# Moving the eviction of the transposed row maxima from VectorE to ScalarE in two attentions

## The chip, the cores and the metric

One core of one Trainium2 chip runs the whole program. The metric is device time in microseconds (us) of one execution, the median over runs. Engine names as in the profile: PE is TensorE (PEld its weight loads), DVE is VectorE, ACT is ScalarE, POOL is GpSimd, SP is SyncE, which only issues DMAs here.

## The reference, cut to what matters

The model is a sandwich of two attentions and two feed-forward parts over x of shape (8, 512, 128), with 16 heads of width 8. The first attention is plain; the second is causal, with rotated positions and 4 key-value groups. Between them stands a mixture of 8 experts with top-2 routing.

```python
x = x + _layernorm(_L0_attn_ref(_layernorm(x), ...))   # attention 1: softmax(q k^T) v, 16 heads
x = x + _layernorm(_L0_ffn_ref(_layernorm(x), ...))    # router, 8 experts, top 2
x = x + _layernorm(_L1_attn_ref(_layernorm(x), ...))   # attention 2: causal, 4 kv groups
x = x + _layernorm(_L1_ffn_ref(_layernorm(x), ...))    # token mix, squared relu, gate
```

What the change touches is inside both softmaxes: each needs the maximum of every row of scores before the exponential.

## The kernel before, in words

The batch of 8 goes through each attention in steps b. In a steady step four things run beside one another: image b+2 is projected, b+1 is prepared, b is attended to, b-1 is finished. A step has 16 units u; in unit u PE works on head group g = u // 4 (four heads) and tile t = u % 4. The score matrix is computed twice: once with queries on the partitions (`score`, L527, eight units ahead), from which DVE takes row maxima (`maximum`, L689, two per unit), and once with keys on the partitions (`score_t`, L497), from which ACT takes exponentials (L629, four per unit, two per half unit). In attention 2 the mask is added by small matmuls (L507, L537), and the tiles shorten with t. `values` (L484) multiplies the exponentials of the unit before by V, between the two halves of a unit.

The maxima get into the second score matrix as two more rows of the contraction: 50 rows in L497 against 48 in L527. For that, DVE splits the negated maxima of a group into two bf16 terms (`split_max`, L700 and L704), PE transposes them into the shared PSUM bank PM (L440, four small transposes), an engine copies them to SBUF (`MT`, 8 partitions x 512, bf16), and SP sends MT with two DMAs (`load_max`, L865) into the operand of L497, which waits for them (`m_loaded`) at the first tile of each group.

PM is shared by many items, each with its unit of the step (`MISC`): m1 at unit 1, m2 at 5, m3 at 9, m0 (of the next image) at 13; transposes and projections stand at the other units. In attention 1 routing items stand at 1.5, 5.5 and 9.5, that is in the first half of the unit after, behind `values`. PE emits item u at the end of its unit u; it can write PM only when the item before has been read (`misc_free`). ACT reads its items (`evict`) at the end of its unit u, behind the four exponentials. DVE reads its items (`read_item`) in unit u+1, in front of that unit's first maximum. m0 to m3 are DVE's. In the first step (`OPENING_STEP`) no exponentials run, and DVE reads m0 only at the end of unit 15, behind all maxima of the step. At unit 13 of seven steps of attention 1 (and in the opening step) ACT also copies one expert's weights (`route_scalar`, L972, 128 x 1024) behind its items. There are 8 images x 4 groups x 2 attentions = 64 such copies.

All engines run their queues in order, with an order written out by hand; there is no planner.

Of the kernel before, what the change touches and what calls it, by code (L numbers as in the profile page):

```python
# [13 lines left out]
ACT = mybir.ActivationFunctionType  # L14
# [3 lines left out]
T = 512  # L18
# [4 lines left out]
HG = 4  # L23
NG = NH // HG
# [103 lines left out]
def build(nc, x_in, weights, rows, experts, params, rope, fill, causal, out):  # L128
# [6 lines left out]
    with ExitStack() as ctx:  # L135
# [199 lines left out]
        def attention(tag, causal, kv_heads, wq, wk, wv, wo, bias, q_scale, k_scale, roped, fills, clears,  # L335
# [248 lines left out]
            def scalar(act):  # L584
                def evict(b, u):
                    item = plan(b)[u]
                    if item not in ("xT", "q", "k", "v", "xoT") and item[0:2] != "zT":
                        return
                    misc_evict(act, b, u)
                    if item == "xT":  # L590
                        ins = nc.scalar.activation(XNT[:, b % 2, :], PM[:, :], ACT.Copy)
                    elif item in ("q", "k"):
                        k = int(item == "k")
                        n_out = KROWS if k else D
                        if b != FIRST_STEP:
                            act.wait_ge(S["split"], (b + 1) * 8 + 4 * (k + 1))
                        ins = nc.scalar.activation(QS[0:n_out, k, :], PM[0:n_out, :], ACT.Copy,  # L597
                                                   scale=k_scale if k else q_scale)
                    elif item == "v":
                        if b == -1:  # L600
                            act.wait_ge(cleared, clears)
                        ins = nc.scalar.activation(
                            VO[:, (b + 1) % 2, :, 0:kv_heads, 0:HD],
                            PM[:, :].rearrange("p (i h d) -> p i h d", i=NT, d=HD)[:, :, 0:kv_heads, :], ACT.Copy)
                    elif item[0:2] == "zT":
                        ins = nc.scalar.activation(ZRB, PM[:, :], ACT.Identity, bias=w("router_t"),
                                                   scale=w("router_s"))
                    else:
                        ins = nc.scalar.activation(XOT[:, :], PM[:, :], ACT.Copy)
                    ins.then_inc(S["misc_free"], 1)  # L610

                def drain_group(b, g, before_it):
                    act.wait_ge(S["pv_done"], b * UNITS + (g + 1) * NT)
                    if before_it is not None:
                        act.wait_ge(S["misc_full"], before_it)
                    nc.scalar.activation(OT[:, :], PV[:, :], ACT.Copy).then_inc(S["ot_ready"], 1)

                def unit(b, u):
                    st = stages(b)
                    g, t = divmod(u, NT)  # L620
                    for half in (0, 1):
                        if "attend" in st:
                            if half == 0 and (b or u >= 4):
                                act.wait_ge(S["pv_done"], b * UNITS + u - 3)
                            if half == 0 and b == 0 and u == 0 and ready is not None:
                                act.wait_ge(ready, 2)
                            for j in (1, 0):
                                act.wait_ge(S["b_full"], (b * UNITS + u) * HG + half * 2 + 2 - j)
                                nc.scalar.activation(P[:, u % 4, 2 * half + j, q0(t):T], ONE_B[j][:, q0(t):T],  # L629
                                                     ACT.Exp).then_inc(S["p_ready"], 1)  # L630

                        if half == 0 and "attend" in st and t == 0 and g > 0:
                            first = b == 0 and g == 1
                            drain_group(b, g - 1, None if first else
                                        misc_count(b, place(b, "oT3" if g == 1 else f"oT{g - 2}")))
                        if half == 0 and "finish" in st and u == 0:
                            drain_group(b - 1, NG - 1, misc_count(b, -1))
                        if half == 0 and u - 0.5 in plan(b):
                            evict(b, u - 0.5)
                    if u in plan(b):  # L640
                        evict(b, u)
                return unit, evict
# [39 lines left out]
            def vector(v):  # L682
# [49 lines left out]
                def read_item(b, u, part):  # L732

                    item = plan(b)[u]
                    if item[0:2] == "oT":
                        g = int(item[2])
                        if part == 0:
                            v.wait_ge(S["misc_full"], misc_count(b, u))
                        divide(b, b - 1 if g == NG - 1 else b, g, part)
                    elif item in ("m0", "m1", "m2", "m3") and part == 0:  # L740
                        v.wait_ge(S["misc_full"], misc_count(b, u))
                        g = int(item[1])
                        mb = b + 1 if item == "m0" else b
                        if (mb or g >= 2):

                            v.wait_ge(m_loaded[(g + 2) % NG], (mb + 1 if g >= 2 else mb) * 16 * M_DMAS)
                        nc.vector.tensor_copy(MT[:, g % 2, :], PMb[0:MAX_PARTS * HG, 0:T]).then_inc(S["misc_free"], 1)
                    elif item[0:2] == "lr" and part == 0:
                        v.wait_ge(S["misc_full"], misc_count(b, u))
                        n = int(item[2:])  # L750
                        if n:
                            v.wait_ge(r_pool, seen_count(n - 1))
                        nc.vector.tensor_tensor(
                            LG[:, :, :], PM[:, 0:NT * NE].rearrange("p (i e) -> p i e", e=NE),
                            row("router_b").unsqueeze(1).to_broadcast([128, NT, NE]), ALU.add
                        ).then_inc(S["misc_free"], 1)
                    elif item[0:2] == "lr":
                        v.wait_ge(S["misc_free"], misc_count(b, u))
                        n = int(item[2:])
                        for i in range(NT):  # L760
                            ins = nc.vector.max(TOPS[:, i, :], LG[:, i, :])
                        ins.then_inc(r_top, 1)
                        v.wait_ge(r_top, n * TOP_LINKS + 1)
                        for i in range(NT):
                            ins = nc.vector.max_index(INDEX[:, i, :], TOPS[:, i, :], LG[:, i, :])
                        ins.then_inc(r_top, 1)
                    elif item[0:4] == "rank" and part == 0:
                        v.wait_ge(S["misc_full"], misc_count(b, u))
                        n, at = int(item[4:]), NT * NE
                        if n:  # L770
                            v.wait_ge(r_slot, n * SLOT_LINKS)
                        ins = nc.vector.tensor_tensor(
                            RANK[:, :, :], PM[:, 0:at].rearrange("p (i e) -> p i e", e=NE),
                            row("ebase").unsqueeze(1).to_broadcast([128, NT, NE]), ALU.add)
                        if n == NB - 1:
                            ins = nc.vector.tensor_copy(COUNT[:, :], PM[:, at:at + NE])
                        ins.then_inc(S["misc_free"], 1)
                    elif item == "out" and part == 0:
                        v.wait_ge(S["misc_full"], misc_count(b, u))
                        pm = PM[:, :].rearrange("p (i d) -> p i d", i=NT)  # L780
                        if b != 1:
                            v.wait_ge(S["x_done"], b - 1)
                        if bias:
                            ins = nc.vector.tensor_tensor(
                                Y[:, :, :], pm, row(bias).unsqueeze(1).to_broadcast([128, NT, D]), ALU.add)
                        else:
                            ins = nc.vector.tensor_copy(Y[:, :, :], pm)
                        ins.then_inc(S["misc_free"], 1)
# [13 lines left out]
                def unit(b, u):  # L802
# [4 lines left out]
                    for i in range(NT):  # L807
# [11 lines left out]
                            split_max(b + 1, 0, i - 2)  # L819
                        if "finish" in st:  # L820
                            finish(b, u, i)
                    if b == OPENING_STEP and u == UNITS - 1:
                        read_item(b, place(b, "m0"), 0)
                    if "finish" in st and b >= LAST_STEP - 1 and u == 9:
                        add_output(v, b)
                return unit
# [968 lines left out]
```

## Time and profile before

| | us |
|---|---|
| median of 3 runs | 1156.0 (1154.29 to 1157.29) |
| the profiled execution, its own time | 1156.58 |
| its span, first to last instruction | 1154.8 |
| PE busy | 966.6 (84%) |
| DVE busy | 881.9 (76%) |
| ACT busy | 697.0 (60%) |
| POOL busy | 579.6 (50%) |

Attention 1 takes the stretch up to about 460 us, the experts up to about 700 us, attention 2 up to about 1080 us, with the last token mix partly beside it and partly behind it. Busy shares are means over all of these.

### The profile page before, as it was taken

How to read it: one execution, taken by the hardware profiler on the slowest of the kernel's cores; microseconds unless marked ns; L12 is line 12 of the kernel's file. 1: busy time of each engine (PE TensorE's matmuls, PEld its weight loads, DVE VectorE, ACT ScalarE, POOL GpSimd, SP SyncE). 2: the span in 40 equal slices, each digit the busy share in tenths (PEclk: the TensorE clock that was granted, in tenths of full speed). 3: DMA queues.
4: the chain of work that ended last, by engine and by line, in shares of the span. 5: the costliest groups of instructions: out<-in, count | busy, mean ns of one | idle time of the engine just before them, and what ended most of it. 6: DMA issues, size and time to landing. Idle time of an engine off the chain costs nothing.

```text
span 1154.8 us, 23160 instructions
## 1 busy us (share of the span) xinstructions
PE 966.6 (84%) x8129; PEld 469.8 (41%) x8129; DVE 881.9 (76%) x1977; ACT 697.0 (60%) x1415; POOL 579.6 (50%) x711
## 2 busy tenths in 40 slices
PE   1699999989899999429999865899989999998763
PEld 0123323323232332218887642445444444454442
DVE  4889989798978886337779876777777787678496
ACT  1278877677767787307777622755656556567641
POOL 1423446675848362542153755847668664311154
PEclk9899999899989998859999975988989889899886
DMA  7455362626344423216787642221121321200011
GB/s 207 102 156 162 130 193 97 200 98 184 119 157 133 143 86 126 85 59 194 249 260 229 202 140 64 69 57 56 53 59 40 86 61 29 78 3 3 1 28 46
DMA packets 86940, 128.30 MB, mean 111 GB/s; under 512 B 12324, under 2 KB 59684, under 8 KB 85796
## 3 DMA queue, kind: packets, MB, share of 16 engines
q1 hardware_dynamic: 82728, 118.42, 34.1%
q0 software_dynamic: 4096, 8.40, 2.4%
q8 instruction: 65, 1.06, 0.4%
q14 instruction: 51, 0.42, 0.1%
HBM read 64.13 MB, written 62.13 MB: 109 GB/s over the span
## 4 chain that ended last, share of the span: by engine, by line
PE 29%; DVE 10%; POOL 9%; issue 4%; ACT 3%; DMA 1%; SPq 0%; POOLq 0%; DVEq 0%; ACTq 0%
PE PV L484 5%; PE PS L1184 3%; PE PS L1186 3%; PE PS L1185 3%; PE PS L527 3%; DVE MX L689 3%; PE PS L497 2%; DVE stat L248 2%; PE PS L507 1%; POOL XN L277 1%; ACT arena L629 1%; PE PM L447 1%; POOL rstd L272 1%; PE PS L537 1%; PE PV L1195 1%
## 5 line engine op out<-in xcount | busy, mean ns | idle before, releaser
L689 DVE TENSOR_REDUCE MX<-PS 128x2 f32<-128x1024 f32 (+3 forms) x512 | 517.7, 1017 | 144.2 <-PE PS L537 81.7
L629 ACT ACTIVATE arena<-PS 128x512 f32<-128x512 f32 (+3 forms) x1024 | 476.6, 518 | 203.1 <-PE PS L507 110.9
L527 PE MATMUL PS<-ops 48*128 48x512 bf16 (+3 forms) x1024 | 312.0, 368 | 48.3 <-DVE MX L689 27.0
L497 PE MATMUL PS<-ops 50*128 50x512 bf16 (+3 forms) x1024 | 315.8, 362 | 32.8 <-DMA ops<-MT 16.6
L484 PE MATMUL PV<-arena,VO 128*32 128x512 f32 (+3 forms) x2048 | 252.7, 568 | 1.2 <-ACT arena L629 1.2
L527 PEld LDWEIGHTS PS<-ops 48*128 48x128 bf16 x1024 | 82.3, 96 | 278.8 <-issue 180.8
L269 POOL TENSOR_TENSOR ve<-mv,eps 128x4 f32<-128x4 f32 x56 | 15.0, 268 | 257.3 <-DVE mv L257 256.7
L497 PEld LDWEIGHTS PS<-ops 50*128 50x128 bf16 x1024 | 88.1, 94 | 114.2 <-ACT arena L629 70.2
L537 PE MATMUL PS<-W 64*128 64x64 bf16 x1024 | 109.2, 199 | 0.0
L507 PE MATMUL PS<-W 64*128 64x64 bf16 x1024 | 107.5, 196 | 0.0
L507 PEld LDWEIGHTS PS<-W 64*128 64x128 bf16 x1024 | 89.2, 100 | 18.9 <-issue 3.9
L1307 DVE TENSOR_TENSOR HL<-H,HH 128x512 fp32r<-128x512 f32 x92 | 70.5, 766 | 21.9 <-ACT HH L1251 20.3
L537 PEld LDWEIGHTS PS<-W 64*128 64x128 bf16 x1024 | 80.8, 101 | 12.1 <-issue 5.4
L1284 POOL TENSOR_TENSOR ZL<-ZF,ZH 128x512 fp32r<-128x512 f32 x23 | 30.2, 1314 | 86.8 <-ACT ZH L1265 79.0
L1060 POOL DMA_INDIRECT grouped_rows<-ZB,SLOT x64 | 63.3, 989 | 19.5 <-issue 18.0
L1247 ACT ACTIVATE H<-PS,PARAMS 128x512 f32<-128x512 f32 x92 | 61.0, 694 | 10.6 <-PE PS L1186 10.4
L272 POOL TENSOR_TENSOR rstd<-ve,minus_half 128x4 f32<-128x4 f32 x56 | 59.7, 1066 | 4.4
L484 PEld LDWEIGHTS PV<-arena,VO 128*32 128x32 f32 x2048 | 41.4, 111 | 46.5 <-issue 37.2
L396 POOL TENSOR_TENSOR SPL<-QS,zero 128x512 bf16<-128x512 f32 (+1 forms) x30 | 33.5, 1117 | 45.1 <-ACT QS L597 40.2
L1416 POOL DMA_INDIRECT YG<-grouped_rows,SLOT x48 | 46.3, 965 | 13.9 <-issue 13.9
L430 PE MATMUL PM<-XNT,W 128*128 128x512 f32 (+1 forms) x64 | 40.8, 723 | 7.6 <-DVE XO L727 5.2
L1016 POOL TENSOR_TENSOR GAP<-TOPS 128x4 f32<-128x4 f32 x8 | 1.6, 200 | 87.3 <-DVE SELS L961 87.3
(176 smaller groups left out, 1605.5 us busy)
## 6 DMA issues: line engine op xcount, KB each, us to landing
WB<-expert_weights SPq DMA_DIRECT2D x46, 512.0 KB, 5.0
grouped_rows<-RT SPq DMA_DIRECT2D x80, 256.0 KB, 2.7
ops<-scratch_q SPq DMA_DIRECT2D x64, 192.0 KB, 3.8
expert_weights<-WST SPq DMA_DIRECT2D x8, 1024.0 KB, 7.0
scratch_q<-SPL SPq DMA_DIRECT2D x16, 384.0 KB, 2.6
ops<-scratch_k SPq DMA_DIRECT2D x32, 192.0 KB, 4.2
ZTK<-grouped_rows SPq DMA_DIRECT2D x23, 256.0 KB, 4.5
grouped_rows<-YOUT SPq DMA_DIRECT2D x23, 256.0 KB, 4.1
```

What stands on the lines that cost most here:

```text
L272: pool.tensor_tensor(rstd[:, slot, :], ve[:, slot, :], minus_half[:, :].to_broadcast([128, NT]), ALU.pow).then_inc(chain, 1)
L484: m = pe.matmul(PV[32 * j:32 * j + 32, q0(t):T], VO[:, b % 2, t, kv, :], P[:, u % 4, j, q0(t):T], start=(t == 0), stop=(t == NT - 1))
L497: return pe.matmul(ONE_B[j][:, q0(t):T], KO[r, b % 2, keys_at(h), t * 128:(t + 1) * 128], QO[r, b % 2, h // 2, q0(t):T], start=True, stop= ...
L507: return pe.matmul(ONE_B[j][:, first:first + TILE_ROWS], CAUSAL[r, 1, piece, :], CAUSAL[r, 0, piece, at:at + TILE_ROWS], start=False, stop ...
L527: return pe.matmul(PAIR_A[j // 2][:, at:at + keys(i)], QO[r, b % 2, h // 2, i * 128:(i + 1) * 128], KO[r, b % 2, keys_at(h), 0:keys(i)], s ...
L537: return pe.matmul(PAIR_A[j // 2][:, first:first + TILE_ROWS], CAUSAL[r, 2, piece, :], CAUSAL[r, 0, piece, at:at + TILE_ROWS], start=False ...
L629: nc.scalar.activation(P[:, u % 4, 2 * half + j, q0(t):T], ONE_B[j][:, q0(t):T], ACT.Exp).then_inc(S["p_ready"], 1)
L689: nc.vector.tensor_reduce(MX[:, b % 2, g, i, :].rearrange("p (r k) -> p r k", r=2)[:, :, j // 2], PAIR_A[j // 2].rearrange("p (r s) -> p r ...
L1060: pool.indirect_dma_start(RS, bass.IndirectOffsetOnAxis(ap=SLOT[:, n, k, i:i + 1], axis=0), ZB[:, n % 3, i, :], None).then_inc(r_scattered ...
L1247: nc.scalar.activation(H[:, k, :], hidden_bank(k), ACT.Gelu, bias=bias1(n, k)).then_inc(e_h, 1)
L1307: nc.vector.tensor_tensor(HL[:, n % 2, k, :], H[:, k, :], HH[:, n % 2, k, :].bitcast(F32), ALU.subtract).then_inc(e_hl, 1)
L1416: pool.indirect_dma_start(fetched(n)[:, k, i, :], None, RS, bass.IndirectOffsetOnAxis(ap=SLOT[:, n, k, i:i + 1], axis=0)).then_inc(c_in[n ...
```

## The change

ACT takes over the copy of m0 to m3 from PM into MT. It does it where it reads its other items, at the end of unit u, behind the unit's four exponentials and ahead of the next unit's; DVE did it in unit u+1 between two maxima. The waits go with it: for the transposes and for the loads that last read that half of MT. The special read of m0 at the end of the opening step on DVE goes; ACT reads it at unit 15 like any item.

```diff
             def scalar(act):
                 def evict(b, u):
                     item = plan(b)[u]
-                    if item not in ("xT", "q", "k", "v", "xoT") and item[0:2] != "zT":
+                    if item not in ("xT", "q", "k", "v", "xoT", "m0", "m1", "m2", "m3") and item[0:2] != "zT":
                         return
                     misc_evict(act, b, u)
-                    if item == "xT":
+                    if item[0] == "m":
+                        g = int(item[1])
+                        mb = b + 1 if item == "m0" else b
+                        if mb or g >= 2:
+                            act.wait_ge(m_loaded[(g + 2) % NG], (mb + 1 if g >= 2 else mb) * 16 * M_DMAS)
+                        ins = nc.scalar.activation(MT[:, g % 2, :], PMb[0:MAX_PARTS * HG, 0:T], ACT.Copy)
+                    elif item == "xT":
...
-                    elif item in ("m0", "m1", "m2", "m3") and part == 0:
-                        v.wait_ge(S["misc_full"], misc_count(b, u))
-                        g = int(item[1])
-                        mb = b + 1 if item == "m0" else b
-                        if (mb or g >= 2):
-
-                            v.wait_ge(m_loaded[(g + 2) % NG], (mb + 1 if g >= 2 else mb) * 16 * M_DMAS)
-                        nc.vector.tensor_copy(MT[:, g % 2, :], PMb[0:MAX_PARTS * HG, 0:T]).then_inc(S["misc_free"], 1)
...
-                    if b == OPENING_STEP and u == UNITS - 1:
-                        read_item(b, place(b, "m0"), 0)
```

## Rows read from the trace of the kernel before

**Rows 1.** The groups by line and shape: busy us, mean ns, idle before.
```profile
L629 ACT ACTIVATE arena<-PS 128x512 f32<-128x512 f32 x640 | 348.1, 599 | 104.1 <-PE PS L497 82.4 <-PE PS L507 17.9
L629 ACT ACTIVATE arena<-PS 128x128 f32<-128x128 f32 x128 | 28.6, 273 | 25.6 <-PE PS L507 23.6 <-issue 1.8
L747 DVE COPY MT<-PM 8x512 bf16<-8x512 bf16 x64 | 25.7, 402 | 0.0
```

**Rows 2.** The timeline around m2 of image 0, attention 1: start, length, instructions, idle before.
```profile
70.53 2.22 ACT L629 ACTIVATE arena<-PS 128x512 f32<-128x512 f32 x4 [0.36 <-PE PS L497]
...
73.44 2.22 ACT L629 ACTIVATE arena<-PS 128x512 f32<-128x512 f32 x4 [0.69 <-PE PS L497]
...
70.61 0.39 PE L440 MATMUL PM<-ident_b,MS 128*8 128x128 bf16 x4
...
72.99 0.39 PE L497 MATMUL PS<-ops 50*128 50x512 bf16 x1
...
71.93 0.40 DVE L747 COPY MT<-PM 8x512 bf16<-8x512 bf16 x1
...
73.70 2.36 DVE L689 TENSOR_REDUCE MX<-PS 128x2 f32<-128x1024 f32 x2 [0.24 <-PE PS L527]
```

**Rows 3.** The timeline of ACT around m2 of image 4, attention 2.
```profile
872.53 1.70 ACT L629 ACTIVATE arena<-PS 128x384 f32<-128x384 f32 x4 [0.55 <-PE PS L507]
874.92 0.66 ACT L629 ACTIVATE arena<-PS 128x256 f32<-128x256 f32 x2 [0.69 <-PE PS L507]
```

**Rows 4.** The timeline of the opening step's end, attention 1.
```profile
47.65 0.39 PE L440 MATMUL PM<-ident_b,MS 128*8 128x128 bf16 x4
...
49.46 0.40 DVE L747 COPY MT<-PM 8x512 bf16<-8x512 bf16 x1
...
52.57 0.61 PE L497 MATMUL PS<-ops 50*128 50x512 bf16 x2 [3.64 <-DMA ops<-MT]
...
53.21 0.60 ACT L629 ACTIVATE arena<-PS 128x512 f32<-128x512 f32 x1 [7.73 <-PE PS L497]
```

**Rows 5.** The timeline of the opening step's end, attention 2.
```profile
710.04 0.59 PE L440 MATMUL PM<-ident_b,MS 128*8 128x128 bf16 x4
...
710.67 0.41 DVE L747 COPY MT<-PM 8x512 bf16<-8x512 bf16 x1
...
713.70 0.61 PE L497 MATMUL PS<-ops 50*128 50x512 bf16 x1 [2.53 <-DMA ops<-MT]
```

**Rows 6.** The timeline of ACT around m0 at unit 13 of step 0.
```profile
95.49 1.06 ACT L972 ACTIVATE WST<-WS 128x1024 fp32r<-128x1024 f32 x1
96.44 2.16 ACT L629 ACTIVATE arena<-PS 128x512 f32<-128x512 f32 x4
99.00 1.09 ACT L629 ACTIVATE arena<-PS 128x512 f32<-128x512 f32 x2 [0.40 <-PE PS L497]
```

**Rows 7.** The timeline of DVE, SP and PE towards the border of steps 1 and 2.
```profile
144.64 0.40 DVE L747 COPY MT<-PM 8x512 bf16<-8x512 bf16 x1
...
148.30 1.34 SPq L865 DMA_DIRECT2D ops<-MT  x2
...
151.01 0.39 PE L497 MATMUL PS<-ops 50*128 50x512 bf16 x2 [1.70 <-DMA ops<-MT]
```

**Rows 8.** PE's waits: total, times, longest; 54:460 us first, then 700:1080 us.
```profile
PE PS L497 <- DMA ops<-MT: 7.5, 5, 1.7
PE PS L527 <- DVE MX L689: 5.4, 13, 1.0
...
PE PS L527 <- DVE MX L689: 14.3, 10, 6.1
PE PS L497 <- ACT arena L629: 9.9, 18, 3.8
```

**Rows 9.** Busy us by engine, granted clock, DMA: steps 2 and 3 of attention 1.
```profile
154.10:206.70 52.60, 48.87 (x332) 16.29 (x330) 46.61 (x96) 40.43 (x77) 27.66 (x41) 0.99 0.45 138
206.70:263.30 56.60, 53.13 (x332) 16.75 (x330) 47.35 (x99) 40.45 (x77) 36.66 (x50) 0.89 0.46 143
```

## The prediction

> **What bounds the kernel now.** I read the groups by line and shape first, for the price of the moved copy on either engine [rows 1]; then the timeline around ordinary copies, for what stands beside them [rows 2, 3]; then the places where PE really waits for the maxima, which are the two opening steps and some step borders [rows 4, 5, 7]; then PE's waits as a list [rows 8].
>
> In the attentions PE, ACT and DVE run as one loop. The reader is to see it in rows 2: ACT works off four exponentials in 2.22 us, two for the second half of unit 5 and two for the first half of unit 6; behind the first two PE runs the values; behind the values the next half unit's scores (72.99), and from these come ACT's next exponentials (73.44). ACT stood idle 0.69 before them. So the loop is exponentials, values, scores, exponentials; the two exponentials of the first half lie beside the values and have room. DVE has its copy at 71.93, then a maximum, then waits 0.24 for PE at 73.70: it is close behind PE, but it is PE that it waits for. From 54 to 460 us PE waits 5.4 us for a maximum altogether, from 700 to 1080 us 14.3, of which one wait at attention 2's opening is 6.1 [rows 8].
>
> **Part 1, DVE loses 64 copies.** Each is 0.402 us, 25.7 in all, and DVE never stood idle in front of one [rows 1]: the waits that move with the copy were always over. What it is worth is not 25.7. Where DVE waits for PE soon after the copy, as in rows 2, the next maxima start up to 0.4 earlier and the waiting grows by as much. It would pay where PE waits for a maximum just behind a copy; following the timeline from each of the 64 copies until DVE has been idle 0.4 in total, I found PE waiting for DVE only at two places in attention 1, where the longest such wait is 1.0 [rows 8], and at none in attention 2. I take 0. From below the bound is all PE waits for maxima without that opening, 5.4 + 14.3 - 6.1 = 13.6 us of gain [rows 8].
>
> **Part 2, ACT gains 64 copies: price.** No row shows ACT copying 8 x 512 bf16. The nearest rows are the exponentials, also PSUM to SBUF: 0.599 for 512 columns, 0.273 for 128 [rows 1], so the columns set the length, and I take 0.60. Ends: 0.27, if few partitions or bf16 make it cheap, and 1.06, the longest copy in rows 6 (1024 columns). In a queue the price is smaller, since neighbours overlap: two exponentials take 1.09 [rows 6], so one more costs 0.49 (0.16 and 0.95 for the ends).
>
> **Part 3, ordinary units: is it covered?** ACT's new wait is for transposes that end at 71.00, while its second exponential of the half ends near 71.6 [rows 2], so it waits for nothing; and PE emits the transposes ahead of the scores which ACT would read next, so a late transpose would hold up ACT anyway. Queued behind the copy are the two exponentials of the next unit's first half, and PE's second-half scores wait for the banks that these empty. They end at 72.75 now (70.53 + 2.22) and at 73.24 then. PE wants the first of the two banks at 72.99, when the earlier exponential is over (about 72.75), and the second some 0.2 later (two such matmuls take 0.61 together [rows 4], one 0.39 [rows 2]), about when the later one ends. ACT is free again 0.2 before it got its next scores (0.69 - 0.49). Covered, with 0.2 to spare on ACT and little on the bank. Attention 2 shows the same 0.69 of idle time [rows 3] and shorter exponentials. Where a routing item follows in attention 1, PE has about 1 us more between values and scores. Price 0. If this cover is gone, all of 0.49 is paid: 64 x 0.49 = 31 us at most.
>
> **Part 4, units with an expert's weights.** At unit 13 of steps 0 to 6 of attention 1 ACT is full: two exponentials, the weights (1.06), then four exponentials with no idle time between [rows 6]. The copy pushes all of it by 0.49, and the loop with it; the 0.40 of idle time at 99.00 stands behind the next loop and gives nothing back. POOL, which reads the weights two units later, has time. At five of the borders PE then waits anyway for m0 of the next image (1.70 in the first, 7.5 in all five [rows 7, 8]): in SP's order m0's DMAs stand behind those of the split keys, which POOL makes, and SP issues them at 148.30 although DVE's copy ended at 145.04 [rows 7]. There the 0.49 goes into the wait. Steps 0 and 6 have no such wait: 2 x 0.49 = +0.98.
>
> **Part 5, the two openings.** Here MT is on the path: PE idles until its DMAs land [rows 4, 5]. In attention 1 the transposes end at 48.04, but DVE copies only behind its last maximum, until 49.86, and PE starts 2.71 after that. ACT is idle (7.73) and would copy from 48.09 to 48.69: -1.17. SP's queue has nothing else in front. In attention 2 DVE is free in time and copies from 710.67 to 711.08; ACT would do it from 710.68 to 711.28: +0.20. With the ends of part 2 the first is -1.5 to -0.7, the second -0.1 to +0.7.
>
> Here a rule of the Trainium skill speaks against the change: the page "ScalarE: Activation LUTs", section "Rules for kernel authors", sends simple elementwise work to VectorE. The second opening, where 0.41 on DVE would become 0.60, is the one place where that difference would be paid by itself; paid at all 64 copies it would be 64 x 0.2 = 12.7 us, 1169, which asks for an ACT that is never idle, and rows 2 and 3 show 0.69.
>
> **Part 6, what else moves.** m1 to m3 reach SP up to 0.9 us earlier; they are needed two or more units later, so nothing. PM is read earlier, and its next item comes later anyway: nothing.
>
> **Sum.** -1.17 + 0.20 + 0.98 + 0 = about 0. Against the profiled execution's 1156.58 (span 1154.8, 1.8 around it) that is 1156.6; that execution lay 0.6 over the median of the runs, so as a median I say 1156.0. With the cheap copy (0.27, 0.16 in the queue) -1.5 - 0.1 + 0.3 = -1.3; with the dear one (1.06, 0.95) -0.7 + 0.7 + 1.9 = +1.9, besides cover lost in part 3. The likeliest case by itself lies in 1153.5 to 1159.
>
> **The rivals.**
> (a) Slower: the cover in ordinary units is too thin. The mechanism is the second bank of the first half: the copy with its two semaphore waits takes more than about 0.6 between exponentials, so PE's last score matmul of a unit starts late. For it: the bank has next to no room in rows 2, and PE already waits 9.9 us for exponentials in attention 2 [rows 8]. Against it: shorter tiles and 0.69 idle there [rows 3]. It decides from 0.2 beyond my price; at 0.15 of loss in the 38 units without routing items or weights (7 in attention 1, 31 in attention 2), 5.7 us: 1161.7.
> (b) Faster: DVE is the bound after all. DVE is busy 47 of 53 us in a step [rows 9], and a maximum that is 0.4 earlier may let the next scores go. At most 13.6 us: 1142; at a third of that 1151.5. Against it: PE's short waits for DVE lie elsewhere, mostly at step borders.
> (c) The clock. Two consecutive steps with the same instructions took 52.6 and 56.6 us, at a granted clock of 0.99 and 0.89 of full speed (2.4 GHz, against 1.2 in the slow stretches), and PE was busy 48.9 and 53.1 us with the same 332 matmuls [rows 9]; the slow stretch came after the wait for m0 at the border. Moving these borders by a microsecond, or filling 0.5 of the wait, can take such a stretch away or add one: about 4 us each, 1152.0 or 1160.0.
> (d) The change doesn't do what it says, because ACT's copy waits for a load that was not over. DVE's never did [rows 1], and ACT asks about 1 us earlier for loads that were issued some 20 us before (m2's copy at 71.93 follows m0's load, behind 49.86 [rows 2, 4]); no change of time, 1156.
>
> **How the numbers follow.** Chances: the forecast 0.64; (a) 0.10; (b) 0.06; (c) faster 0.10, slower 0.08; (d) 0.02. A change of 0.3%, 3.5 us, is about what a measurement of this kernel can tell from none. (b) and faster (c) make 0.16 faster, (a) and slower (c) 0.18 slower, the rest 0.66 the same. The range takes in both cases of (c) and the milder half of (a): 1152.0 to 1161.0; beyond it lie most of (b) and the rest of (a).
>
> **What would show it.** Right: PE's first L497 of attention 1 starts about 1.2 earlier, that of attention 2 about 0.2 later against its own transposes; ACT's copy shows 0.60; the idle time before the exponentials behind a copy falls from 0.69 to about 0.2; DVE's idle time grows by about 25; units 13 of steps 0 and 6 are 0.5 longer. Wrong: PE's waits for exponentials grow by several us (a); its waits for maxima shrink by more than 2 (b); steps of 52.6 and 56.6 change their number (c).

## The result and the profile after

| | us |
|---|---|
| after, median of 15 runs | 1150.54 (1145.24 to 1154.81) |
| before, median of 15 runs in the same session | 1154.29 (1149.44 to 1158.36) |
| ratio, 95% interval | 0.9964 (0.9949 to 0.998) |
| the profiled execution after, its own time; its span | 1153.61; 1151.8 |

The kernel became faster by 0.36%, and the interval excludes no change. 1150.5 lies 1.5 us below the range, and the forecast was no change. Of the 5.5 us between the forecast's 1156.0 and this time, 1.7 are the kernel before itself, whose median is 1154.29 in the table above; 3.8 are the change.

The page of the kernel after: busy time of each engine, and the granted clock in 40 slices.

```profile
PE 963.7 (84%) x8129; PEld 469.3 (41%) x8129; DVE 863.7 (75%) x1913; ACT 719.6 (62%) x1479; POOL 578.1 (50%) x711
...
PEclk9799999899999999559999975988989899899886
```

Its groups by line and shape, which answer to [rows 1]:

```profile
L635 ACT ACTIVATE arena<-PS 128x512 f32<-128x512 f32 x640 | 347.1, 597 | 92.5 <-PE PS L497 71.4 <-PE PS L507 18.6
...
L595 ACT ACTIVATE MT<-PM 8x512 bf16<-8x512 bf16 x64 | 36.7, 573 | 5.5 <-PE PM L440 5.5
```

All 64 copies are on ACT, at 573 ns each. What was idle time before the exponentials fell from 104.1 to 92.5 us, and DVE is busy 18.2 us less; PE does the same 8129 matmuls. None of this is a bound that went away.

The timeline of the kernel after, at the places of [rows 4], [rows 2], [rows 6], [rows 7], the next border, and [rows 5] (start, length, instructions, idle before):

```profile
47.65 0.59 PE L440 MATMUL PM<-ident_b,MS 128*8 128x128 bf16 x4
...
48.27 0.59 ACT L595 ACTIVATE MT<-PM 8x512 bf16<-8x512 bf16 x1 [2.88 <-PE PM L440]
...
51.56 0.61 PE L497 MATMUL PS<-ops 50*128 50x512 bf16 x2 [2.65 <-DMA ops<-MT]
...
71.91 0.57 ACT L595 ACTIVATE MT<-PM 8x512 bf16<-8x512 bf16 x1
72.39 1.05 ACT L635 ACTIVATE arena<-PS 128x512 f32<-128x512 f32 x2
73.85 2.22 ACT L635 ACTIVATE arena<-PS 128x512 f32<-128x512 f32 x4 [0.42 <-PE PS L497]
...
74.11 1.23 DVE L695 TENSOR_REDUCE MX<-PS 128x2 f32<-128x1024 f32 x1 [0.56 <-PE PS L527]
...
95.89 0.57 ACT L595 ACTIVATE MT<-PM 8x512 bf16<-8x512 bf16 x1
96.37 1.04 ACT L968 ACTIVATE WST<-WS 128x1024 fp32r<-128x1024 f32 x1
97.32 2.13 ACT L635 ACTIVATE arena<-PS 128x512 f32<-128x512 f32 x4
99.84 1.08 ACT L635 ACTIVATE arena<-PS 128x512 f32<-128x512 f32 x2 [0.39 <-PE PS L497]
...
148.99 1.28 SPq L861 DMA_DIRECT2D ops<-MT  x2
...
151.59 0.39 PE L497 MATMUL PS<-ops 50*128 50x512 bf16 x2 [1.01 <-DMA ops<-MT]
...
201.59 1.28 SPq L861 DMA_DIRECT2D ops<-MT  x2
...
205.16 0.39 PE L497 MATMUL PS<-ops 50*128 50x512 bf16 x2 [1.93 <-DMA ops<-MT]
...
704.94 0.59 PE L440 MATMUL PM<-ident_b,MS 128*8 128x128 bf16 x4
...
705.57 0.59 ACT L595 ACTIVATE MT<-PM 8x512 bf16<-8x512 bf16 x1 [2.58 <-PE PM L440]
...
708.78 0.61 PE L497 MATMUL PS<-ops 50*128 50x512 bf16 x1 [2.71 <-DMA ops<-MT]
```

The reader is to see four things. In unit 6 (72.39 to 73.85) ACT is still idle 0.42 before its next exponentials: the cover holds, and DVE merely waits 0.56 for PE where it waited 0.24. At unit 13 the copy stands in a full queue. Of the border waits for m0 the first is 1.01 where it was 1.70, the second 1.93. And the first opening starts 1.0 earlier than before, at 51.56.

PE's waits in 54:460 us (total, times, longest), answering to [rows 8]:

```profile
PE PS L497 <- DMA ops<-MT: 5.9, 5, 1.9
PE PS L527 <- DVE MX L695: 5.4, 13, 1.0
```

PE's waits for DVE are the same 5.4; those for m0 fell by 1.6. That is less than the time that went: cut as in [rows 9], from one step's third exponential to the next step's, steps 1 to 6 of attention 1 took 50.5, 52.6, 56.6, 52.7, 56.5 and 50.4 before (319.3), and 49.4, 53.8, 54.2, 52.6, 52.6 and 50.8 after (313.3). The steps of 56 us are gone. The windows of steps 2 and 3 of the kernel after, columns as in [rows 9]:

```profile
153.80:207.50 53.70, 48.92 (x330) 16.27 (x330) 45.72 (x95) 41.83 (x80) 28.09 (x41) 0.99 0.49 142
207.50:261.70 54.20, 50.77 (x333) 16.38 (x330) 45.67 (x93) 42.00 (x80) 35.67 (x49) 0.95 0.46 143
```

and of the long stretch over steps 1 to 5, first of the kernel before, then of the one after:

```profile
140.00:390.00 250.00, 233.05 (x1511) 74.77 (x1511) 214.67 (x430) 186.60 (x346) 155.53 (x209) 0.94 0.50 153
```

```profile
140.00:390.00 250.00, 231.52 (x1559) 76.94 (x1556) 214.07 (x429) 196.80 (x371) 156.01 (x209) 0.99 0.52 156
```

PE did more matmuls in the same 250 us, in less busy time, at a granted clock of 0.99 against 0.94. With two levels, 1.2 and 2.4 GHz, 0.94 means 0.06 x 250 / 0.5 = 30 us at the lower one, 0.99 some 5, as far as two digits tell. Where these stretches lie, the windows of the kernel before around the border of steps 2 and 3 show:

```profile
196.00:206.00 10.00, 8.31 (x60) 2.42 (x56) 8.99 (x16) 7.64 (x14) 9.18 (x16) 1.00 0.70 231
206.00:216.00 10.00, 10.00 (x48) 2.44 (x44) 6.79 (x16) 5.23 (x11) 7.40 (x9) 0.51 0.39 78
216.00:226.00 10.00, 10.00 (x70) 3.38 (x67) 8.14 (x11) 8.87 (x18) 6.12 (x7) 0.98 1.03 328
```

PE waits 1.39 for m0 until 204.51, and from 206 on the clock is at half; PE is busy all the time and gets 48 matmuls done where the next 10 us hold 70. The same holds behind all five waits for m0 of the kernel before, which are 1.70, 1.39, 1.55, 1.44 and 1.45 long; the 10 us behind each:

```profile
151.00:161.00 10.00, 9.57 (x56) 2.30 (x56) 7.48 (x17) 6.83 (x13) 5.11 (x7) 0.83 0.53 105
204.50:214.50 10.00, 9.99 (x47) 1.86 (x47) 7.56 (x16) 5.91 (x11) 7.70 (x10) 0.58 0.50 103
260.20:270.20 10.00, 9.57 (x56) 2.29 (x56) 7.70 (x17) 6.82 (x13) 6.80 (x9) 0.83 0.46 103
313.80:323.80 10.00, 10.00 (x47) 1.82 (x47) 7.61 (x16) 5.93 (x11) 7.72 (x10) 0.58 0.49 102
369.40:379.40 10.00, 9.67 (x56) 2.30 (x57) 7.41 (x9) 6.88 (x13) 8.31 (x9) 0.83 0.64 137
```

So the question for the experiments: is it the shorter wait at the border that took the slow stretches away, and is it the copy that shortens the wait?

### The profile page after: what moved, and what is told of

Read it like the earlier page. It is cut to its first block, busy times and chain, and to the rows that moved or that the text cites. A ratio compares the mean times of both kernels' runs of the same rounds, so it can differ in the third digit from the quotient of the medians.

```text
span 1151.8 us, 23160 instructions
## 1 busy us (share of the span) xinstructions
PE 963.7 (84%) x8129; PEld 469.3 (41%) x8129; DVE 863.7 (75%) x1913; ACT 719.6 (62%) x1479; POOL 578.1 (50%) x711
## 3 DMA queue, kind: packets, MB, share of 16 engines
q8 instruction: 65, 1.06, 0.4%
## 4 chain that ended last, share of the span: by engine, by line
PE 31%; DVE 10%; POOL 7%; issue 4%; ACT 2%; DMA 1%; SPq 0%; POOLq 0%; DVEq 0%; ACTq 0%
PE PV L484 6%; PE PS L1180 3%; PE PS L1182 3%; PE PS L1181 3%; PE PS L527 3%; DVE MX L695 3%; PE PS L497 2%; DVE stat L248 2%; PE PS L507 1%; POOL XN L277 1%; ACT arena L635 1%; PE PS L537 1%; PE PM L447 1%; PE PM L433 1%; PE PV L1221 1%
## 5 line engine op out<-in xcount | busy, mean ns | idle before, releaser
L635 ACT ACTIVATE arena<-PS 128x512 f32<-128x512 f32 (+3 forms) x1024 | 473.5, 515 | 181.4 <-PE PS L507 104.4
L527 PE MATMUL PS<-ops 48*128 48x512 bf16 (+3 forms) x1024 | 309.7, 366 | 46.3 <-DVE MX L695 25.5
L497 PE MATMUL PS<-ops 50*128 50x512 bf16 (+3 forms) x1024 | 312.5, 360 | 33.8 <-ACT arena L635 18.0
L484 PEld LDWEIGHTS PV<-arena,VO 128*32 128x32 f32 x2048 | 41.4, 111 | 46.3 <-issue 36.8
L1412 POOL DMA_INDIRECT YG<-grouped_rows,SLOT x48 | 46.2, 962 | 13.9 <-issue 13.9
L447 PE MATMUL PM<-W,OT 128*128 128x128 f32 x256 | 43.3, 293 | 2.6 <-ACT XR L612 2.0
```

Source lines behind the costliest of these rows:

```text
L447: m = pe.transpose(PM[:, i * 128:(i + 1) * 128], OT[:, i * 128:(i + 1) * 128], ident)
L484: m = pe.matmul(PV[32 * j:32 * j + 32, q0(t):T], VO[:, b % 2, t, kv, :], P[:, u % 4, j, q0(t):T], start=(t == 0), stop=(t == NT - 1))
L497: return pe.matmul(ONE_B[j][:, q0(t):T], KO[r, b % 2, keys_at(h), t * 128:(t + 1) * 128], QO[r, b % 2, h // 2, q0(t):T], start=True, stop= ...
L527: return pe.matmul(PAIR_A[j // 2][:, at:at + keys(i)], QO[r, b % 2, h // 2, i * 128:(i + 1) * 128], KO[r, b % 2, keys_at(h), 0:keys(i)], s ...
```

## The experiments

**Theory.** The copy of m0 at unit 13 delays the loop by some 0.45 in steps 0 to 6 of attention 1, m0's DMAs don't move with it, so PE waits about 1.0 instead of 1.45 at the border, and after the shorter wait the clock stays at 2.4 GHz. **Rivals**: DVE's relief (copies m1 to m3 would do it too), the opening of attention 1, or an accident of when the borders fall. The first four kernels ran in one session (before: 1155.65, 23 runs); the kernel after again, the half of the useless work and the first two kernels with SP's order changed in another (1158.05, 11 runs); the useless matmuls and the last kernel in a third (1156.31, 14 runs).

### Only m0 on ACT

m0 goes to ACT as in the change, in the openings too; m1 to m3 stay on DVE.

```diff
-                    if item not in ("xT", "q", "k", "v", "xoT") and item[0:2] != "zT":
+                    if item not in ("xT", "q", "k", "v", "xoT", "m0") and item[0:2] != "zT":
...
-                    elif item in ("m0", "m1", "m2", "m3") and part == 0:
+                    elif item in ("m1", "m2", "m3") and part == 0:
```

> ACT copies only m0 (unit 13 of each step, and the opening's); m1 to m3 stay on DVE. Border theory (ACT's copy at unit 13 of attention 1 shortens PE's wait for m0 at the step borders, and slow-clock stretches behind those borders go): the whole gain, about -4 us against the kernel before, PE's waits there about 1.0 instead of 1.4 to 1.7. DVE theory (every copy taken from DVE gives its part): a quarter of it, about -1. Opening theory (only the earlier start of attention 1 counts): about -1.

Measured: 1146.31 (6 runs), ratio 0.9905 (0.9882 to 0.9929), more than expected. Its windows of steps 2 and 3, its long stretch, and its waits for m0 in 54:460 us:

```profile
152.50:205.10 52.60, 48.81 (x331) 16.27 (x330) 46.47 (x97) 40.89 (x78) 27.62 (x41) 1.00 0.47 142
205.10:257.70 52.60, 48.64 (x331) 16.26 (x330) 46.61 (x97) 40.79 (x77) 36.14 (x50) 1.00 0.50 151
...
140.00:390.00 250.00, 230.47 (x1565) 76.71 (x1564) 220.56 (x449) 194.22 (x362) 155.84 (x213) 1.00 0.51 156
```

```profile
PE PS L497 <- DMA ops<-MT: 4.9, 5, 1.0
```

Every border wait is about 1.0, and no step is long. The balance of steps 1 to 6 closes with the clock: 319.3 to 310.7 is -8.6; units 13 are 0.45 longer (3.44 against 2.99), six times, +2.7; the waits went from 7.5 to 4.9, -2.6; what is left, -8.7, goes by this balance to the 30 us at half the clock.

### Only m1 to m3 on ACT

The copy of m0 stays on DVE, the opening's too; the branch on ACT is the change's own.

```diff
+                    if item not in ("xT", "q", "k", "v", "xoT", "m1", "m2", "m3") and item[0:2] != "zT":
...
+                    elif item == "m0" and part == 0:
```

> ACT copies m1 to m3; m0 stays on DVE, the opening's too. Border theory: no change within 1 us, borders wait 1.4 to 1.7 us as before. DVE theory: about -3 us. Opening theory: 0.

Measured: 1156.61 (12 runs), 1.0 (0.9977 to 1.0023). The clock of its long stretch is 0.94, as before, and its waits for m0 add up to 7.2 (7.5 before):

```profile
140.00:390.00 250.00, 232.31 (x1510) 73.72 (x1509) 211.56 (x415) 191.15 (x360) 155.15 (x208) 0.94 0.50 153
```

48 copies that leave DVE and come to ACT are worth nothing that shows, with an interval of some 2.7 us to either side. That a gain from DVE and a price on ACT cancel in it is unlikely: in 54:460 us PE waits 5.7 for maxima (5.4 before) and 5.7 for exponentials (5.1 before).

### The copies left on DVE, and useless work on ACT at unit 13

The kernel before, with a copy of 8 x 512 at the end of ACT's unit 13 in steps 0 to 6 of attention 1, whose result nobody reads.

```diff
+                    if u == 13 and 0 <= b < NB - 1 and not causal:
+                        nc.scalar.activation(W2[0:MAX_PARTS * HG, 0:T // 2].bitcast(BF16),
+                                             W[0:MAX_PARTS * HG, 0:T], ACT.Copy)
```

> The kernel before, all copies on DVE, with one more ACT copy of 8 x 512 that nobody reads, behind the items of unit 13 in steps 0 to 6 of attention 1. Border theory: faster than before by 2 to 3 us although work is added, since units 13 get 0.45 longer, the border waits fall to about 1.0 and slow-clock stretches go. DVE theory and opening theory: 0.5 to 1 us slower (steps 0 and 6 have no wait to hide it in).

Measured: 1148.29 (6 runs), 0.9926 (0.9902 to 0.9949), a larger gain than expected. Its long stretch and waits:

```profile
140.00:390.00 250.00, 231.62 (x1576) 77.55 (x1572) 222.46 (x456) 194.09 (x361) 156.37 (x210) 1.00 0.51 156
```

```profile
PE PS L497 <- DMA ops<-MT: 4.8, 5, 1.0
```

A kernel that does seven more instructions than before, and nothing less, is faster by 0.7%. DVE is relieved of nothing here, and every real copy is where it was: it is the delay that pays.

### Only the openings' m0 on ACT

In both attentions; DVE's special read at the end of the opening step goes, as in the change.

```diff
-                    if item not in ("xT", "q", "k", "v", "xoT") and item[0:2] != "zT":
+                    if item not in (("xT", "q", "k", "v", "xoT", "m0") if b == OPENING_STEP else ("xT", "q", "k", "v", "xoT")) and item[0:2] != "zT":
```

> ACT copies only m0 of the two opening steps; all other copies on DVE. Border theory: about -1 us from the earlier start, borders as before. Opening theory: all of the -4. DVE theory: 0.

Measured: 1155.4 (12 runs), 0.9997 (0.9977 to 1.0016). Its timeline at the opening:

```profile
51.38 0.61 PE L497 MATMUL PS<-ops 50*128 50x512 bf16 x2 [2.44 <-DMA ops<-MT]
```

PE starts 1.2 earlier, as worked out, and the time doesn't show it, though an interval of 0.2% to either side can't tell 1 us from nothing. In its profile step 1 even started at 105.1, against 103.6 before, since two units of step 0 were long (4.32 and 4.21 where 2.91 is usual). The kernel after did the same in its first profile (104.4). The windows around the slow stretch of that opening, first of the kernel before, then of the kernel after:

```profile
49.00:59.00 10.00, 6.14 (x23) 1.02 (x23) 5.60 (x16) 3.54 (x7) 4.13 (x6) 0.51 0.51 133
```

```profile
46.00:63.00 17.00, 13.42 (x54) 2.74 (x55) 11.01 (x20) 7.38 (x14) 9.49 (x11) 0.50 0.63 157
```

In these two profiles the stretch at half clock grew from 10 to 17 us and took the microsecond. It doesn't always: in the second profile of the kernel after, with m0 alone, and in the first and the last kernel with SP's order changed, all with the same copy in this opening, it stayed at 10, and there the earlier start is kept. From the start of the transposes to the cut at the start of step 1 it is 55.9 before, 56.8 and 57.4 in the two profiles with 17 us, and 54.7 to 55.5 in those four.

### The kernel after, again

> The changed kernel as it is, beside the others. If m1 to m3 on ACT cost nothing, as the kernel with these alone says (1.0 of before), it stands where m0 alone stood, 0.99 of before (-9 us). If they take something back once the borders run at full clock, it stays near 0.996 (-4 us); its profile then shows in which steps.

Measured: 1148.29 (6 runs), 0.992 (0.9895 to 0.9945): twice the gain of the first session, with an interval that doesn't touch that of the first (0.9949 to 0.998). Its waits in 54:460 us are 5.9 in all, one of them 1.85, the others 0.99 to 1.06, as in the first profile. The long wait is again the one at the border of steps 2 and 3, and again the only one with a stretch at 1.2 GHz behind it. So the full change is not told apart from m0 alone (0.9905), and its size varies by some 5 us from session to session.

### Half of the useless work

The filler with 8 x 256 in place of 8 x 512; its result is unread too.

```diff
+                        nc.scalar.activation(W2[0:MAX_PARTS * HG, 0:T // 4].bitcast(BF16),
+                                             W[0:MAX_PARTS * HG, 0:T // 2], ACT.Copy)
```

> The kernel before with half the filler (8 x 256) at unit 13 of steps 0 to 6 of attention 1: units 13 get about 0.25 longer and the border waits fall to about 1.2. Border theory, if the wait's length decides by degrees: some borders keep a slow stretch, -3 to -5 us; if every shortening does: -8 as with the full filler; if 1.2 is still too long a wait: 0.

Measured: 1147.82 (6 runs), 0.9918 (0.9891 to 0.9946). Unit 13 takes 3.27, the border waits are 1.12 to 1.23, the clock of the long stretch 0.99. Behind the longest of the five, 1.23, the clock still fell (0.66 over the next 10 us), behind the other four it didn't. So half the delay, which shortens the waits by some 0.25, brings a gain that is not told apart from that of the whole (0.9926).

### Useless work on PE inside the wait

The kernel before, with five matmuls at the place of PE's wait for m0 at the borders into steps 1 to 5 of attention 1; their result is overwritten. The waits of the kernel before stand at the borders into steps 2 to 6: four of the five are filled, the one into step 6 is left as it was, and the border into step 1 gets matmuls though it has no wait (its unit takes 3.89 where it took 3.08).

```diff
+                    if half == 0 and j == 1 and u == 0 and 1 <= b <= 5 and not causal:
+                        pe.wait_ge(S["p_ready"], b * UNITS * HG - 1)
+                        r = rows_of(h % 2, 0, TERM_ROWS)
+                        for _ in range(5):
+                            pe.matmul(ONE_B[j][:, 0:T], KO[r, b % 2, keys_at(h), 0:128], QO[r, b % 2, h // 2, 0:T],
+                                      start=True, stop=True)
```

> The kernel before, and in attention 1 PE does five matmuls of 512 columns, whose results are overwritten, in the wait for m0 at the first unit of steps 1 to 5; no engine gets later by it, since m0 lands after them. If the slow-clock stretches come from PE standing idle there: they go, the borders are no longer followed by slow units, and it is 6 to 9 us faster than before (0.992 to 0.995), as with ACT's filler, while m0 lands as late as before. If the gain of the filler came from anything else (the shift of ACT, of the weights' copy, of the step against the transfers): no change, 1.0.

Measured: 1149.71 (9 runs), 0.9943 (0.9917 to 0.9969), as expected. Its timeline at the border of steps 1 and 2, which is filled, and at that of steps 5 and 6, which is not; the 10 us behind the latter; and its long stretch:

```profile
149.30 1.34 SPq L871 DMA_DIRECT2D ops<-MT  x2
...
150.42 1.25 PE L496 MATMUL PS<-ops 48*128 48x512 bf16 x5 [0.19 <-ACT arena L635]
...
152.01 0.39 PE L503 MATMUL PS<-ops 50*128 50x512 bf16 x2 [0.34 <-DMA ops<-MT]
...
362.44 0.39 PE L503 MATMUL PS<-ops 50*128 50x512 bf16 x2 [1.41 <-DMA ops<-MT]
```

```profile
362.40:372.40 10.00, 9.96 (x50) 2.10 (x51) 6.93 (x8) 5.99 (x11) 8.32 (x9) 0.66 0.63 137
...
140.00:390.00 250.00, 235.75 (x1580) 78.56 (x1576) 220.42 (x448) 190.24 (x354) 156.40 (x209) 0.99 0.51 156
```

m0 arrives 2.71 after its issue, as before (148.30 to 151.01 [rows 7]): nothing came earlier, ACT's copy doesn't exist, and steps 2 to 4, each behind a filled border, take 52.6 (52.6, 56.6 and 52.7 before). In one and the same execution the clock is 1.00 over the 10 us behind each of the four filled waits and falls behind the one that was left. So at these borders it is PE's standing idle that brings the slow stretch; a shift of ACT, of the weights' copy or of m0's transfers is not needed.

### Taking the wait away: SP sends m0 ahead of the split keys

In place of filling the wait, SP's order is changed: the store of the keys' split is moved from unit 12 behind m0's load at unit 15. First with m0's copy on ACT, then on the kernel before with all copies on DVE, then that with the copy of attention 1's opening alone on ACT.

```diff
                     if u == 12 and "project" in st:
                         to_scratch(b, 0)
-                        if b != OPENING_STEP:
+                        if b == FIRST_STEP:
                             to_scratch(b, 1)
...
-                    if u == UNITS - 1 and b == OPENING_STEP:
+                    if u == UNITS - 1 and "project" in st and b != FIRST_STEP:
                         to_scratch(b, 1)
```

> Only m0 on ACT, and in SP's order m0's load stands ahead of the split keys' stores in all steps but the first. Border theory: PE's waits for m0 in attention 1 (about 1.0 each) and the one of 2.7 in attention 2 go: 1 x 5 + 2.7 less than with m0 on ACT alone, about 1138 to 1141 us (0.985 of before). Rival: another transfer lands last at the border (the operands loaded next in SP's queue, or the keys' stores come late), and PE waits there as long: 1146, as with m0 alone.

> The kernel before, all copies on DVE, with the same order of SP. Border theory: the waits of 1.4 to 1.7 go from all five borders of attention 1, and the slow-clock stretches behind them without any work added: about -8 (clock) - 5 x 1.4 + what the clock already counts, 1138 to 1143 us, as fast as with m0 on ACT. If the gain came from anything else that ACT's copy at unit 13 does: -3 to -7 at most, the removed waits alone.

> All copies on DVE but m0 of attention 1's opening, which ACT copies, and SP's order with m0's load ahead of the split keys' stores. Against the same order with all copies on DVE (0.981 of before): 1.2 us faster if the earlier start of attention 1 is kept to the end (0.980), the same if a slow-clock stretch in the first units eats it.

| | median us | ratio (95%) | steps 2 to 5 of attention 1 |
|---|---|---|---|
| order, m0 on ACT | 1141.02 | 0.987 (0.9844 to 0.9896) | 52.1 to 52.3 |
| order, all copies on DVE | 1134.93 | 0.9809 (0.978 to 0.9838) | 51.7 |
| the same, the first opening's m0 on ACT | 1135.14 | 0.9847 (0.9809 to 0.9886) | 51.7 |

The second's windows of steps 2 and 3:

```profile
153.00:204.70 51.70, 48.67 (x330) 16.30 (x330) 46.74 (x98) 40.46 (x77) 27.23 (x41) 1.00 0.48 144
204.70:256.40 51.70, 48.68 (x330) 16.29 (x330) 46.75 (x98) 40.46 (x77) 36.14 (x50) 1.00 0.49 152
```

No wait for m0 is left in attention 1, and the steps are 0.9 shorter than the 52.6 of the undisturbed ones. The same order also took the wait at the border of steps 5 and 6 of attention 2 (steps 5 and 6 there: 46.3 and 41.9 before, 43.7 and 40.0 now). In the profiled executions that is 17.7 of the span (1154.8 to 1137.1): 13.9 in steps 1 to 6 of attention 1 and 4.5 in these two steps, with 0.7 lost elsewhere. This version beats both kernels, by more than expected. And now ACT's copy shows as what it is: with no wait to go into, its 0.45 makes a step 52.1 to 52.3 instead of 51.7. The first opening's copy adds nothing that the medians can show (two sessions, 0.9809 and 0.9847), although in its profile the earlier start is kept, as said above.

## Why the prediction was wrong, and where it was right

**The step that failed** is the one of Part 4, "There the 0.49 goes into the wait", at a price of 0. The copy's delay does go into the wait: units 13 grew from 2.99 to 3.44, and four of five border waits fell from about 1.45 (1.70 the first) to about 1.0. But a shorter wait is not neutral. With waits of 1.4 to 1.7 a stretch at 1.2 GHz followed each of the five borders; with 1.0 none did, in the kernel after, with m0 alone and with the filler. Counted over the waits for m0 at these borders in all profiles: behind 18 waits of 0.92 to 1.06 the clock never fell, behind five of 1.12 to 1.23 once, behind 18 of 1.38 to 1.93 it fell 17 times (the exception is a wait of 1.43 in the kernel with the openings alone). These stretches were worth up to 8.7 us (the balance of m0 alone). The mean clock of whole executions goes the same way, as the median of each kernel's runs: 0.900 to 0.904 for the kernel before, 0.904 and 0.901 with m1 to m3 alone and with the openings alone, 0.912 to 0.917 for all kernels that shorten or fill these waits, 0.918 to 0.921 for those that have none. The one border of the kernel after that still waited 1.93 is the one after which the clock fell (0.95 in step 3).

**Rival (c), faster,** named exactly this ("filling 0.5 of the wait can take such a stretch away"), at 1152.0 and a chance of 0.10. What had spoken for it stood in the trace, of which [rows 7 to 9] take two borders: in the kernel before slow stretches lay behind all five, so a change that shortens all five waits in the same way should have weighed more than one that may add or take away a stretch with equal chance. I treated it as a lottery; at these borders it was a cause. It was sized by one stretch, 4 us; there were five, two of them long. That it had a chance at all is no merit of the forecast, whose sum took the shorter wait at a price of 0.

**Part 1 was right** as far as the runs can tell. DVE's relief is worth nothing that shows: m1 to m3 alone give 1.0, and DVE waits 0.56 where it waited 0.24. Rival (b) falls with it; the waits for maxima in attention 1 stayed at 5.4. DVE's idle time grew by 15.2 (its busy time fell by 18.2, the span by 3.0), not by 25: a copy had overlapped both of its neighbours. With it two maxima took 2.67 (from 70.79 to 73.46), without it 2.36: 0.31 for a copy, not 0.40.

**Part 2 was nearly right:** 0.57 for the copy (0.60 taken), 0.45 in ACT's full queue (0.49 taken). The copies waited for nothing but the transposes, 5.5 us in all, which are the two openings (2.88 and 2.58), so rival (d) is out. **Part 3 was right:** units 1, 5 and 9 with a copy on ACT took as long as before, idle time before the next exponentials 0.42 where I had 0.2; rival (a) didn't occur. Its sign did: PE's waits for exponentials in 54:460 us grew from 5.1 to 8.4. But they are 5.7 with m1 to m3 alone and 9.3 with the filler, where ACT has none of the copies, so they grew with the full clock and not by a lost cover. (Of the units that (a) counts, attention 1 has 6 and not 7, by the table of items, so its 5.7 should be 5.6.)

The rule of the Trainium skill that I weighed ("ScalarE: Activation LUTs", section "Rules for kernel authors") sends relu, max, min, add and mul to VectorE; I took a copy to be of their kind. At the measured 573 against 402 ns, 64 copies would cost 64 x 0.17 = 11 us if ACT were never idle; 48 of the 64 cost nothing that shows. Where nothing covers the copy its price is there: with m0 ahead of the keys, ACT's m0 copy makes each step 0.5 longer.

**Part 4's +0.98** for steps 0 and 6 is there in its size (step 6: 50.8 against 50.4) and is small beside the rest.

**Part 5** gave the second opening its +0.20, measured as +0.18: from the end of the transposes, 704.94 + 0.59, to 708.78 it is 3.25, against 3.07 in [rows 5]. In the first, PE did start 1.0 to 1.2 earlier, but whether the -1.17 reaches the end is open. In the profile after it is lost: the start of step 1 is 0.8 later than before, behind a longer slow stretch. In four of the six profiles with this copy it is kept, and the time of that copy alone, 0.9997, can't decide it.

**What eats the rest** of the profile after: at attention 2's first step it was 4.9 ahead, at its last 3.2. Attention 2's step 0 took 45.8 against 44.4. That this isn't the change is seen in the last kernel above, whose attention 2 has all its copies on DVE: there step 0 took 45.8 too. What the two have in common is the clock: 0.66 over the 10 us from 744 in the one and from 732 in the other, against 0.83 over those from 751 before.

**Open:** why m0 took 3.57 from issue to use at the border of steps 2 and 3 in the first profile of the kernel after (201.59 to 205.16) and 3.49 in the second, against 2.58 with m0 alone; that one wait keeps a slow stretch. Why the gain was 0.36% in one session and 0.8% in another is open as well; the sessions with the experiments ran on different chips, and nothing here tests whether that is the reason. Nor is it known why one wait of 1.43 had no slow stretch behind it.

## What to carry to other kernels

A wait of PE is not only its own length: look at the granted clock in the windows behind it, and price a change that lengthens or shortens a recurring wait by the slow stretches that follow, once for each time it recurs. If a change makes a kernel faster by delaying something, the delay is a symptom: look for what the wait is for (here a load queued behind stores it doesn't need) and move that, which gave 1.9% where the copy had given 0.4 and 0.8%. Before crediting an offload, run its delay without its relief.

## What the hardware showed that was not expected

- A useless copy on ACT (0.9926, and 0.9918 at half its size) and useless matmuls in a wait (0.9943) each make the kernel faster: of the 30 us at 1.2 GHz in the long stretch at most some 7 are left.
- How little went with it: behind the border waits of 1.39 to 1.70 of the kernel before a slow stretch followed every time; behind those of 0.94 to 1.04 of m0 alone none did.
- A slow stretch comes in sizes: 10 us behind some borders of the kernel before, 3 to 4 behind the others, although their waits differ little (1.39 and 1.55).
